# Two-layer transformer kernel: where GpSimd fills block 1's stack and value buffers in the opening of the first layer

**Trace summary.** How to read it: one execution, slowest core, us unless ns; L and a number is a source line. 1 busy time by engine, 2 the same in 40 slices (tenths; PEclk the granted TensorE clock), 3 DMA queues, 4 the chain that set the end, 5 groups by cost and what they waited for, 6 DMA issues and landing times.

```text
span 1328.5 us, 16280 instructions
## 1 busy us (share of the span) xinstructions
PE 1156.7 (87%) x5872; PEld 751.2 (57%) x5872; DVE 820.2 (62%) x1674; ACT 477.0 (36%) x866; POOL 178.1 (13%) x121
## 2 busy tenths in 40 slices
PE   4588988989757899999999999567999999899996
PEld 1243333435336688888888888533344443378885
DVE  3556667564865756666666656536778888544444
ACT  0015543535422322222222222111666667743221
POOL 5412132210112001110101100140001010010000
PEclk9669988979658999999999999776899999999999
DMA  6624150321011232223132221075053634000000
GB/s 225 97 54 76 39 91 18 74 41 37 1 40 58 78 115 92 64 92 99 63 101 91 64 62 51 0 137 102 33 101 72 103 73 119 2 0 17 16 1 32
DMA packets 51601, 87.35 MB, mean 66 GB/s; under 512 B 11169, under 2 KB 20929, under 8 KB 50113
## 3 DMA queue, kind: packets, MB, share of 16 engines
q1 hardware_dynamic: 51520, 86.32, 26.5%
HBM read 68.57 MB, written 17.72 MB: 65 GB/s over the span
## 4 chain that ended last, share of the span: by engine, by line
PE 70%; DVE 18%; issue 3%; ACT 3%; POOL 3%; DMA 2%; SPq 0%; DVEq 0%; POOLq 0%; ACTq 0%
PE bank L1277 23%; PE bank L1286 13%; PE bank L1224 7%; PE bank L1239 7%; PE bank L1164 6%; DVE mx L966 4%; PE bank L1205 3%; PE bank L1268 2%; PE bank L1189 2%; DVE stats L766 2%; ACT probs L675 1%; PE bank L1249 1%; DVE x_nat L775 1%; PE bank L1111 1%; DVE h_lo L1043 1%
## 5 line engine op out<-in xcount | busy, mean ns | idle before, releaser
L966 DVE TENSOR_REDUCE mx<-bank 128x1 f32<-128x307 f32 (+1 forms) x512 | 269.2, 574 | 80.2 <-PE bank L1205 79.3
L675 ACT ACTIVATE probs<-bank 128x512 f32<-128x512 f32 (+1 forms) x448 | 243.6, 593 | 164.2 <-PE bank L1224 163.5
L1205 PE MATMUL bank<-ks,qs 48*128 48x308 f32 (+1 forms) x512 | 200.3, 471 | 44.7 <-DVE mx L966 34.1
L1224 PE MATMUL bank<-qs,ks 64*128 64x512 f32 (+1 forms) x448 | 172.1, 487 | 19.4 <-ACT probs L675 16.0
L1224 PEld LDWEIGHTS bank<-qs,ks 64*128 64x128 f32 (+1 forms) x448 | 70.3, 186 | 184.4 <-ACT probs L675 128.5
L716 ACT ACTIVATE silu<-bank 128x512 f32<-128x512 f32 x96 | 57.4, 598 | 282.7 <-PE bank L1277 282.7
L1277 PE MATMUL bank<-x_th,m_hi 128*128 128x512 f32 x384 | 153.0, 398 | 6.6 <-DVE prod L1031 6.6
L1277 PE MATMUL bank<-x_th,m_lo 128*128 128x512 f32 x384 | 151.8, 395 | 0.0
L1277 PE MATMUL bank<-x_tl,m_hi 128*128 128x512 f32 x384 | 150.6, 392 | 0.0
L1031 DVE TENSOR_TENSOR prod<-bank,silu 128x512 f32<-128x512 f32 x96 | 66.2, 690 | 123.2 <-PE bank L1277 123.2
L1205 PEld LDWEIGHTS bank<-ks,qs 48*128 48x128 f32 x512 | 91.8, 208 | 84.4 <-DVE mx L966 63.2
(11 more groups left out here) (166 smaller groups left out, 1675.5 us busy)
## 6 DMA issues: line engine op xcount, KB each, us to landing
qs<-park SPq DMA_DIRECT2D x96, 128.0 KB, 4.3
c_wide<-park_c SPq DMA_DIRECT2D x64, 192.0 KB, 2.8
m_raw<-in_moe SPq DMA_DIRECT2D x8, 1152.0 KB, 6.4
c_wide<-park_c SPq DMA_DIRECT2D x64, 128.0 KB, 2.9
park<-st_hi SPq DMA_DIRECT2D x24, 256.0 KB, 2.0
park<-st_lo SPq DMA_DIRECT2D x24, 256.0 KB, 2.3
ks<-park SPq DMA_DIRECT2D x48, 128.0 KB, 7.6
c_wide<-park_c SPq DMA_DIRECT2D x64, 64.0 KB, 2.7
```

The lines of the kernel that those rows point to most:

```text
L675: nc.scalar.activation(probs[0:n, s % P_RING, :], score_b[s % SCORE_N][0:n, :], ACT.Exp, scale=HD ** -0.5).then_inc(L.exp_done, 1)
L966: V.reduce_max(mx[:, par, qt, h:h + 1], max_b[n % MAX_N][:, first:], AX).then_inc(L.max_done, 1)
L1205: mm(max_b[n % MAX_N][:, first:], qs[b % 2][rows, h // 2, qt * P:(qt + 1) * P], ks[b % 2][rows, h // 2, first:], start=True, stop=True).th ...
L1224: mm(score_b[s % SCORE_N][0:n, :], ks[b % 2][rows, h // 2, at:at + n], qs[b % 2][rows, h // 2, :], start=True, stop=True).then_inc(L.score ...
```

**Timings so far.**

- median of 3 runs: 1338.05 us
- lowest, highest: 1325.69, 1346.19 us
- the profiled execution: 1330.84 us, span 1328.5 us
- TensorE matmuls busy: 1156.7 us (87%)
- VectorE busy: 820.2 us (62%)
- ScalarE busy: 477.0 us (36%)
- GpSimd busy: 178.1 us (13%) in 121 instructions
- shares of the chain that ended last: TensorE 70%, VectorE 18%, ScalarE 3%, GpSimd 3%, issue 3%, DMA 2%

**Computes.**

```python
h = nan_to_num(hidden_states)
Q, K, V = proj(wq), proj(wk), proj(wv)
Q = Q * cos + rotate_half(Q) * sin
K = K * cos + rotate_half(K) * sin
scores = where(cam, einsum('bhqd,bhkd->bhqk', Q, K) / sqrt(hd), neg)
probs = softmax(scores)
last = probs[..., -1, :]
p = clip(last[..., e] / (last[..., e+1:].mean(-1) + 1e-6), 0, 1)   # e = T - rb
v_e = V[..., e, :] * (bern_u < p)[..., None] / rb
V = V.at[..., e+1:, :].add(v_e[..., None, :])
out = einsum('bhqk,bhkd->bhqd', probs, V) @ wo.T
x = layernorm(x + out)
```

**Change tried.** Before, GpSimd issues four fills (v_aug of block 0, then qs, ks and v_aug of block 1) in a row at the step ("stack", 0, 1), that is behind the last subtraction of block 0's chunks and ahead of the gates. After, the first of the four is issued at the step ("stack", 0, 0), behind the second chunk and ahead of the third; the other three are issued at the step ("value", 0, 1), behind the gates, once TensorE has finished the products of that step. The plan and the work of all other engines are as before. In the plan, eight "max" steps (TensorE, VectorE) and then block 1's guards follow the step ("value", 0, 1).

```diff
--- before.py
+++ after.py
@@ -566,8 +566,11 @@
                         pool.wait_ge(L.hi_done, c + 1)
                         nc.gpsimd.tensor_tensor(st_lo[c % 2][:], roped[f][:], st_hi[c % 2][:].bitcast(f32),
                                                 ALU.subtract).then_inc(L.split_done, 1)
-                    if L.rope and (kind, b, j) == ("stack", 0, 1):
-                        fill(L, 2, 6)
+                    if L.rope and (kind, b, j) == ("stack", 0, 0):
+                        fill(L, 2, 3)
+                    if L.rope and (kind, b, j) == ("value", 0, 1):
+                        pool.wait_ge(L.misc_ready, L.use["value", 0, 1] + 1)
+                        fill(L, 3, 6)
                     if kind == "guard" or (kind == "proj" and L.rope):
                         i = ("guard", "proj").index(kind)
                         pool.wait_ge(L.clipped[i], 2 * b + j + 1)
```

**Estimate beforehand.** TensorE bounds the kernel, but a serial chain ordered by GpSimd sets the opening. The guard sum 3.1 to 4.0 us late, with the early 0.8 us gain counted, gave about 3.5 us (0.3%): 1338 to 1341 us, range 1328 to 1354.

**After the run.** New time over old: 1.0041, so close to no change.

| | before | after |
|---|---|---|
| median of 20 runs | 1330.41 us | 1335.27 us |
| lowest, highest | 1325.3, 1346.19 us | 1329.36, 1351.89 us |
| profiled execution, its span | 1330.84, 1328.5 us | 1329.36, 1327.6 us |
| first guard sum of block 1 starts | 55.18 us | 59.56 us |
| first scores of block 0 start | 93.23 us | 96.92 us |

The change makes the kernel slower by 0.41%: ratio 1.0041, 95% interval 1.0023 to 1.0059, which is 5.5 us (3.1 to 7.8) of 1330.4. The ratio compares the fast runs alone: three of the twenty after and two before lay over 1.5% above the fastest of their kernel, and they are in the medians but not in the ratio. The three runs of before that the prediction started from had a median of 1338.05 us; twenty of them have 1330.41.

The account below looks back on a forecast made before the run.

Parts of the forecast that it names:

- The fill that was moved forward: Opening of the first layer, GpSimd: block 0's values fill ahead of the third rotation sum puts about 1.8 us into the chain.
- The waits that fell away: VectorE beside the old fills: small gate products give back about 1.4 us, the mask product about 1.2 us.
- the end of the value products: Block 0's second step of values: forecast to end near 49.4 instead of 50.2, the chain 0.8 us ahead.
- The three terms that the prediction had: Up to the second step of values: fill 1.8 us, less gate products 1.4 and mask product 1.2, makes -0.8 us.
- The late fills: Ahead of block 1's first guard sum: three fills from 49.4 to about 58.3 make it 3.1 to 4.0 us late.
- the case of two fills: VectorE's three scalar operations before the guard sum: if they wait for two fills, it starts near 59.2, 4.0 us late.
- The claim that nothing takes up the delay: Guards to block 1's projections: VectorE's maxima queue behind the guard, TensorE already waited 6.64 us, so the delay stays whole.
- the other side: TensorE's wait before the maxima made up by later slack or higher clock, or calmer runs: 1333 us; no separate chance given.

**Why the prediction was right.**

The main cause of the outcome, 0.41% slower (5.5 us, between 3.1 and 7.8): the three fills of block 1's buffers, 3.51 + 3.51 + 1.80 us on GpSimd, now run directly ahead of block 1's first guard sum. This is GpSimd's addition of the two clipped parts of the input; VectorE has to have it before it can go on, and TensorE before it can project block 1. Before, they ran in idle time of GpSimd, some 12 us earlier. With the same three fills issued behind the guards, and everything else as in the change, the kernel took 0.9993 of the time before (0.9966 to 1.0020). With the late fills made twice in the place of the change it took 1.0103 (1.0067 to 1.0139). The fill that was moved forward adds about 0.5 us net: less what each execution was late before any changed instruction, the guard sum came 3.8 us late after the change and 3.3 us late with the three fills alone moved.

**The fill that was moved forward.** The prediction charged 1.8 us for the fill of block 0's values ahead of the third rotation sum, in which GpSimd adds the two parts of a rotated chunk. Measured: that sum started 2.43 us later, of which 0.56 us was there before the first changed instruction, so 1.87 us.

**The waits that fell away.** It credited 1.4 us for two small products that a fill had held up and 1.2 us for a mask product. The products went from 1.75 to 0.37 us and the mask product from 1.39 to 0.34 us, 1.38 and 1.05 us. It forecast the end of the value products 0.8 us earlier. They ended near 49.7 instead of 50.2, and less the 0.56 us of a late start that is 1.0 us earlier. About 0.5 us of it is a term that the prediction did not have, the last two products at 0.69 us instead of 1.22 us: TensorE's granted clock in them was 1.00 (2.4 GHz), and before it was 0.50 (1.2 GHz). The three terms that the prediction had come to 0.6 us earlier and not 0.8, as the mask product gave back 1.05 us and not 1.2; the clock made up for that, which is luck.

**The late fills.** It put the three fills from 49.4 to 58.3 and the guard sum 3.1 to 4.0 us late, by whether VectorE's scalar operations waited for one fill or two. Measured: fills from 49.78 to 59.14, guard sum at 59.56 instead of 55.18, 4.38 us late and 3.8 without the late start. It was the case of two fills: one operation was held for 3.81 us, the next for 2.10 us. Here a profile has to be read with care. The chain of waits names these held VectorE operations (3.73 and 2.03 us) and no fill, as if VectorE were the cause. With the fills doubled VectorE had been ready for 9 us when the guard sum started, 0.07 us behind the last fill. At their usual times the fills would have ended near 58.7, an estimate from their start at 49.78 and 3.51 + 3.51 + 1.80 us. So GpSimd's order alone is enough for about 3.5 of the 4.38 us, and the hold adds about 0.8 us. What the hold alone would have cost isn't shown: the held operations ended at 59.41, and no run has them held without the fills ahead of the guard sum.

**The claim that nothing takes up the delay.** The prediction claimed this up to block 1's projections, and so it was: TensorE's wait for VectorE's maxima of the scores ended at 65.73 instead of 61.35, the full 4.38 us late. Behind that point it had no term and carried the delay to the end, which held only roughly. Block 1's first projection took 4.99 us instead of 6.61 us for the same eight matmuls, so that the delay shrank from 4.38 to 2.76 us at the next rotation sum (73.72 against 70.96). The second projection took 6.03 us instead of 5.11.

These rows of the windows view (busy time and count of each engine, then the granted clock as a share of full speed, DMA share, GB/s) cover the two projections, before and after:

```profile
63.50:70.10 6.60, 6.60 (x11) 2.58 (x10) 1.26 (x3) 0.00 (x0) 0.00 (x0) 0.56 0.00 0
79.90:85.10 5.20, 5.20 (x12) 2.06 (x10) 0.69 (x1) 0.59 (x1) 0.00 (x0) 0.70 0.03 6
```

```profile
67.90:72.90 5.00, 5.00 (x11) 2.02 (x11) 1.25 (x4) 0.00 (x0) 0.00 (x0) 0.74 0.00 0
82.70:88.70 6.00, 6.00 (x11) 2.25 (x10) 0.69 (x1) 0.59 (x1) 0.00 (x0) 0.60 0.02 5
```

Each projection began at a granted clock of 0.50 (1.2 GHz) and ended at 1.00 (2.4 GHz), and these are means over both. In the first projection, which begins near 63.5 before and 67.9 after, the clock was 0.50 up to 69.0 before and 1.00 from 69.5 on; after the change it was 0.50 up to 70.0 and 1.00 from 71.0 on, which is earlier in the projection. In the second it rose later in the projection than before. By 187 us the delay stood at 4.14 us (190.93 against 186.79 for a sum on the same line of the kernel as the guard sums). What the prediction called the other side, a clock that gives the delay back, happened in the opening and was taken away again there.

**The size.** The forecast effect was 3.5 us, the measured one 5.5 us (3.1 to 7.8). The profiled pair can't show where the other 2 us would come from. Its delay goes from 4.1 us at 220 us to 6.9 us at 236, to 1.4 us at 410, and to -1.6 us at 1005 us, in stretches with the same instructions. With only the first fill moved it likewise jumped from -0.1 us at 858 us to -3.5 us at 1005 us, so such jumps of some microseconds come without a cause in the opening. Whether the mean over runs hides a real loss of 2 us behind the opening, or is noise in the interval, stays open.

**The time itself.** The forecast of 1341 us rested on three runs with a median of 1338.05 us. The median of twenty is 1330.41 us before and 1335.27 us after: the range held, and the forecast lies 5.7 us above the median because its base was 7.6 us too high, less some 2 us by which the effect was forecast too small. That the time fell in the range says little for the mechanism: 26 us wide, it would have held with no effect at all. What bears out the mechanism is the guard sum's delay, forecast as 3.1 to 4.0 us and measured as 3.8 us without the late start.

**What to carry to other kernels.**

An idle engine is not free everywhere: work that is moved behind a wait has to be compared with the next item in that engine's own order, and if that item is on the chain, so is all of the moved work that exceeds the idle time ahead of it. Here 8.8 us of fills held up only one operation, by 1.05 us, when they stood 12 us earlier, cost nothing visible 11 us later, and about 4 us of the opening in between. When a chain names an operation that takes several times its usual time, look for what ran beside it on another engine, and test by doubling that.

**What the runs showed of the hardware.**

The hold depends on the operation and not only on its engine. Beside the fill of ks in the kernel before, one-column operations were not held, while products of 16 columns beside the fill of v_aug had been (1.75 us, against 0.37 us beside no fill):

```profile
41.38 3.51 POOL L553 MEMSET ks<- 128x4096 f32 x1
...
42.31 0.14 DVE L929 TENSOR_SCALAR gate_s<-gate_s 16x1 f32<-16x1 f32 x1
```

A fill pays for the meeting too: the fills of ks and v_aug that followed a VectorE operation in progress or waiting took 3.76 and 1.97 us after the change, against 3.51 and 1.80 us where VectorE had nothing of the kind. The Trainium skill, SBUF — State Buffer, "Who interferes with whom", has this as issue order deciding who waits; here VectorE's operation had started at 53.25 and the fill at 53.35, which agrees.
